# A four-layer block on eight cores: the first LoRA layer's seams and its diagonal root reordered, and the rope layer's query, key and value products in three bf16 parts

### What is the reference?

```python
x = x + 0.5 * _L0_ffn_ref(_layernorm(x), gate_w, W1, W2, W3, Ws1, Ws2, Ws3)  # 16 experts, top 4
x = x + _L0_attn_ref(_layernorm(x), w_atten, w_proj)       # causal, rope, 16 heads of 16
x = x + 0.5 * _L0_ffn_ref(_layernorm(x), ...)              # same weights again
x = x + 0.5 * _L1_ffn_ref(_layernorm(x), W, gate_w, A, B)  # LoRA, 8 experts, top 2, rank 16
x = x + _L1_attn_ref(_layernorm(x), Wq, Wk, Wv, Wo)        # landmark mask, window 128
x = x + 0.5 * _L1_ffn_ref(_layernorm(x), W, gate_w, A, B)

def _L1_ffn_ref(x, W, gate_w, A, B):
    probs = softmax(x @ gate_w.T)
    topk_w, topk_idx = top_k(probs, 2)
    topk_w = topk_w / sum(topk_w)
    wmat = 16.0 * scatter(topk_w, topk_idx)
    return x @ W.T + sum_e(wmat[e] * (x @ A[e].T) @ B[e])
```

### Which lines change?

The rope layer's query, key and value weights are split into bf16 high and low parts, in chunks 20, 21 and 22 of the first MoE layer (high by ScalarE, low by VectorE), and its input too; its fp32 products become three bf16 ones. VectorE's low parts of the values move ahead of the first row maximum. At the end of both attentions TensorE's adding of x, transposing of y and projecting stand in another order, without the warming products there. The second MoE layer holds back four chunks instead of five for the end, where they run tile by tile. The first LoRA layer gets its root through the diagonal; its routing compares logits instead of exponentials; x enters its output by a product with twice the identity, so that the next layer's statistics read that sum directly from PSUM, with x copied out by ScalarE. The squared norms come from the variances. The other hunks rename semaphores, count the roots and give PSUM banks.

```diff
-HELD = 2, 5
+HELD = 2, 4
+QKV_AT = 20, 21, 22
...
+        def ln_diagonal(dve, S, src, ready, order, scale=1):
+
+
+            def root_diagonal_of(k, q):
+                dve.wait_ge(ln_root, roots_by(S) - NT + 1 + k)
+                nc.vector.tensor_scalar(root_diagonal[q], ident, root_of(q), None, ALU.mult).then_inc(S["xn"], 1)
+
+            for k, q in enumerate(order):
+                ready(k)
+                link(nc.vector.bn_stats(tile(stats, q, 6), src[q]))
+                link(nc.vector.bn_aggr(tile(mv, q, 2), tile(stats, q, 6)))
+                nc.vector.tensor_scalar(var_eps[:, q:q + 1], mv[:, 2 * q + 1:2 * q + 2], scale * scale * EPS, None,
+                                        ALU.add).then_inc(ln_var, 1)
+                if k:
+                    root_diagonal_of(0, order[0])
+                nc.vector.tensor_scalar(tile(xn, q), src[q], mv[:, 2 * q:2 * q + 1], None, ALU.subtract).then_inc(S["xn"], 1)
+            root_diagonal_of(1, order[1])
+
+        def scaled_tile(pe, S, psT, q):
+            pe.wait_ge(S["xn"], (2, 4)[q])
+            for k in range(KT):
+                tp = nc.tensor.matmul(tile(psT[q], k, P), xn[:, q * D + k * P:q * D + (k + 1) * P], root_diagonal[q],
+                                      start=True, stop=True, skip_group_check=True)
+            tp.then_inc(S["tp"], 1)
...
+        def take_high_tiles(act, S, psT, then):
+            for q in range(NT):
+                act.wait_ge(S["xn"], q + 1)
+                nc.scalar.activation(tile(x, q), psY[q], ACT.Copy, scale=0.5).then_inc(then["x_new"], 1)
+                act.wait_ge(S["tp"], q + 1)
+                nc.scalar.activation(by_tile_hi[:, q], psT[q][:, 0:KT * P].rearrange("p (k c) -> p k c", k=KT),
+                                     ACT.Copy).then_inc(S["xtf"], 1)
...
+                if S is moe[0] and n in QKV_AT:
+                    dve.wait_ge(made_by_scalar, QKV_AT.index(n) + 2)
+                    at = qkv_part(QKV_AT.index(n))
+                    nc.vector.tensor_tensor(qkv_lo[:, at], w_("qkv0")[:, at], qkv_hi[:, at], ALU.subtract).then_inc(vector_split, 1)
...
+                    act.wait_ge(ld_wm, 16)
+                    at = qkv_part(QKV_AT.index(n))
+                    nc.scalar.activation(qkv_hi[:, at], w_("qkv0")[:, at], ACT.Copy).then_inc(made_by_scalar, 1)
...
+            if n > 2:
+                pe.wait_ge(S["P"], last)
+                add_x(C.order[0])
             transpose_P(last)
             if n > 2:
                 transpose_y(0, C.finish[0])
-            keep_warm(WARM_WEIGH, bank[3])
+            pe.wait_ge(S["P"], units)
+            add_x(C.last_tile)
             weigh(last - 1)
-            pe.wait_ge(S["P"], units)
-            add_x()
+            transpose_y(n - 2, C.finish[n - 2])
+            weigh(last)
             if n > 2:
                 project(0, C.finish[0])
-            transpose_y(n - 2, C.finish[n - 2])
-            weigh(last)
+            transpose_y(n - 1, C.finish[n - 1])
             project(n - 2, C.finish[n - 2])
-            transpose_y(n - 1, C.finish[n - 1])
             project(n - 1, C.finish[n - 1])
...
+            def x_low(q):
+                dve.wait_ge(S["xtf"], q + 1)
+                nc.vector.tensor_tensor(by_tile_lo[:, q], rope_psT[q][:, 0:KT * P].rearrange("p (k c) -> p k c", k=KT),
+                                        by_tile_hi[:, q], ALU.subtract).then_inc(S["x_low"], 1)
+
+            x_low(0)
...
+            x_low(1)
...
+                dve.wait_ge(S["v_hi"], NT)
+                for q in range(NT):
+                    val, hi, lo = values(q)
+                    nc.vector.scalar_tensor_tensor(lo, val, root_of(q), hi, ALU.mult, ALU.subtract).then_inc(S["v_lo"], 1)
...
-            w = w_("qkv0").rearrange("p (k n) -> p k n", k=KT)
-
-            def product(ps, q, k, cols):
-                return nc.tensor.matmul(ps, xT(q, k), w[:, k, cols], start=(k == 0), stop=(k == KT - 1))
-
-            pe.wait_ge(ld_wm, 16)
+            def products(ps, q, high, cols, last):
+
+                for k in range(KT):
+                    for xs, w in ((xT_hi, qkv_hi), (xT_hi, qkv_lo)) if high else ((xT_lo, qkv_hi),):
+                        part = w.rearrange("p (k n) -> p k n", k=KT)[:, k, cols]
+                        mm = nc.tensor.matmul(ps, tile(xs, NT * k + q, P), part, start=(high and k == 0 and w is qkv_hi),
+                                              stop=last and k == KT - 1, skip_group_check=True)
+                return mm
+
+            queries_keys, its_values = slice(0, 2 * D), slice(2 * D, 3 * D)
+            pe.wait_ge(vector_split, 3 + len(QKV_AT))
             transpose_tile(pe, S, rope_psT, 0)
             keep_warm(WARM_TILE)
             pe.wait_ge(S["xtf"], 1)
-            product(QK[0], 0, 0, slice(0, 2 * D))
+            products(QK[0], 0, True, queries_keys, False)
+            pe.wait_ge(S["x_low"], 1)
+            products(QK[0], 0, False, queries_keys, True).then_inc(S["qk"], 1)
             transpose_tile(pe, S, rope_psT, 1)
-            product(QK[0], 0, 1, slice(0, 2 * D)).then_inc(S["qk"], 1)
-            pe.wait_ge(S["xtf"], KT)
-            for k in range(KT):
-                mm = product(QK[1], 1, k, slice(0, 2 * D))
-            mm.then_inc(S["qk"], 1)
-            for q in range(NT):
-                for k in range(KT):
-                    mm = product(tile(psV, q), q, k, slice(2 * D, 3 * D))
+            for high in (True, False):
+                mm = products(tile(psV, 0), 0, high, its_values, not high)
+            pe.wait_ge(S["xtf"], NT)
+            products(QK[1], 1, True, queries_keys, False)
+            pe.wait_ge(S["x_low"], NT)
+            products(QK[1], 1, False, queries_keys, True).then_inc(S["qk"], 1)
+            for high in (True, False):
+                mm = products(tile(psV, 1), 1, high, its_values, not high)
             mm.then_inc(S["v"], 1)
...
-            ln_vector(dve, S, [tile(x, q) for q in range(NT)], ready, normalise=False)
-            for q in range(NT):
-                dve.wait_ge(S["xn"], q + 1)
-                nc.vector.scalar_tensor_tensor(junk[q], tile(xn, q), 1.0, tile(xn, q), ALU.mult, ALU.mult,
-                                               accum_out=sqn[:, q:q + 1]).then_inc(S["sq"], 1)
-            take_xT(nc.vector.tensor_copy, dve, S, mark_psT, 1)
+            ln_vector(dve, S, [psUp[q][:, 0:D] for q in range(NT)], ready, normalise=False, scale=2)
+            nc.vector.tensor_scalar(sqn, variances(NT), float(D), None, ALU.mult).then_inc(S["sq"], 1)
             root_ready(dve, S)
             for q in range(NT):
                 nc.vector.tensor_scalar(ones_root[q], c_("ones"), root_of(q), None, ALU.mult).then_inc(S["ones_root"], 1)
+            take_xT(nc.vector.tensor_copy, dve, S, mark_psT, 1)
...
+                act.wait_ge(S["xn"], NT)
+                nc.scalar.activation(tile(x, q), psUp[q][:, 0:D], ACT.Copy, scale=0.5).then_inc(lora[0]["x_new"], 1)
...
             pe.wait_ge(S["ones_root"], NT)
             for q in range(NT):
                 mm = nc.tensor.matmul(psMean, ones_root[q], tile(xn, q), start=(q == 0), stop=(q == 1))
             mm.then_inc(S["mean"], 1)
+            pe.wait_ge(S["xtf"], KT)
+            pe.wait_ge(lora[0]["x_new"], NT)
...
-                ln_tiles(dve, S, ln_src, ready, 2)
+                ln_diagonal(dve, S, ln_src, ready, range(NT), 2)
...
             dve.wait_ge(S["logits"], 1)
-            logits = te(psL[:, 0:n * LE])
-            link(nc.vector.tensor_reduce(most, logits, axis=AX, op=ALU.max, negate=True))
-            nc.vector.tensor_tensor(most, most, rstd[:, 0:n], ALU.mult).then_inc(S["most"], 1)
-            dve.wait_ge(S["exp"], 1)
+            for q in range(n):
+                link.free(nc.vector.max(tile(top, q, LE), tile(psL, q, LE)))
+            link(nc.vector.tensor_copy(lg, psL[:, 0:n * LE]))
+            if S is lora[0]:
+                nc.vector.tensor_scalar(most, te(top)[:, :, 0], -1.0, None, ALU.mult).then_inc(S["most"], 1)
+            else:
+                nc.vector.scalar_tensor_tensor(most, te(top)[:, :, 0], -1.0, rstd[:, 0:n], ALU.mult, ALU.mult).then_inc(S["most"], 1)
...
+            other, own_ = te(lg).unsqueeze(2).broadcast_to(shape), te(lg).unsqueeze(3).broadcast_to(shape)
...
-            for q in range(n):
-                link.free(nc.vector.max(tile(top, q, LE), tile(lexp, q, LE)))
             link(nc.vector.tensor_tensor(equal, other, own_, ALU.is_equal))
-            link.free(nc.vector.tensor_tensor(total, te(top)[:, :, 0], te(top)[:, :, 1], ALU.add))
             link.free(nc.vector.tensor_tensor(both[:, :, :, 0], other, own_, ALU.is_gt))
             link(nc.vector.tensor_tensor(both[:, :, :, 1], equal, lower, ALU.mult))
-            link.free(nc.vector.reciprocal(total, total))
+            dve.wait_ge(S["exp"], n)
+            link.free(nc.vector.tensor_scalar(total, second, 1.0, None, ALU.add))
```

(86 more changed lines are left out.)

17 lines of the change are left out of this document (6 added, 11 removed).

### What does the profiler show before the change?

How to read it: one execution, slowest core, us unless ns; L and a number is a source line. 1 busy time by engine, 2 the same in 40 slices (tenths; PEclk the granted TensorE clock), 3 DMA queues, 4 the chain that set the end, 5 groups by cost and what they waited for, 6 DMA issues and landing times.

```text
span 198.6 us, 4255 instructions; the slowest of 8 cores (197.2 to 198.6 us)
## 1 busy us (share of the span) xinstructions
PE 181.7 (92%) x1596; PEld 140.1 (71%) x1604; DVE 135.6 (68%) x372; ACT 106.5 (54%) x249; POOL 64.4 (32%) x96
## 2 busy tenths in 40 slices
PE   7699899999997999898999999999999887898883
PEld 2378788888885454677588888888887646357651
DVE  1587879766768679998458468555557478788552
ACT  2359787767543587998445244424335204579320
POOL 0399999999980105000110000000000114700010
PEclk9889999999999999999999999999999999999999
DMA  5999996999300000000000000000000000000000
GB/s 76 274 278 342 309 272 192 237 264 279 138 3 0 0 0 0 5 0 3 3 2 0 3 0 0 3 0 0 5 0 0 3 0 0 0 0 3 5 0 26
DMA packets 4772, 13.54 MB, mean 68 GB/s; under 512 B 656, under 2 KB 1296, under 8 KB 4624
## 3 DMA queue, kind: packets, MB, share of 16 engines
q1 hardware_dynamic: 4752, 13.27, 23.3%
HBM read 13.14 MB, written 0.13 MB: 67 GB/s over the span
## 4 chain that ended last, share of the span: by engine, by line
PE 70%; DVE 14%; ACT 8%; issue 4%; DMA 2%; POOL 1%; SPq 0%; DVEq 0%; ACTq 0%; POOLq 0%
PE pp L595 31%; PE pp L647 15%; PE pp L322 4%; PE pp L1072 3%; ACT scratch L821 3%; ACT scratch L830 2%; DVE scratch L787 2%; DMA x<-in_x 2%; PE pp L1404 2%; DVE nmax L781 2%; PE pp L946 1%; PE pp L857 1%; PE pp L887 1%; PE pp L572 1%; PE pp L904 1%
## 5 line engine op out<-in xcount | busy, mean ns | idle before, releaser
L1470 POOL TENSOR_TENSOR w_lo<-scratch,w_hi 128x256 bf16<-128x256 f32 x70 | 49.9, 749 | 2.1 <-ACT w_hi L1494 2.1
L595 PE MATMUL pp<-xT_hi,w_hi 128*128 128x256 bf16 x200 | 50.1, 274 | 0.4 <-DVE QKT L409 0.3
L595 PE MATMUL pp<-xT_lo,w_hi 128*128 128x256 bf16 x200 | 49.5, 273 | 0.0
L595 PE MATMUL pp<-xT_hi,w_lo 128*128 128x256 bf16 x200 | 42.1, 273 | 0.0
L531 ACT ACTIVATE silu<-pp 128x256 f32<-128x256 f32 x50 | 18.9, 379 | 30.5 <-PE pp L595 30.4
L409 DVE TENSOR_TENSOR QKT<-silu,pp 128x256 f32<-128x256 f32 x44 | 18.5, 420 | 21.3 <-ACT silu L531 21.1
L284 POOL TENSOR_TENSOR lnt<-lnt 128x2 f32<-128x2 f32 (+1 forms) x5 | 3.4, 681 | 90.4 <-DVE lnt L298 60.1
L647 PE MATMUL pp<-w_hi,ghi 128*128 128x256 bf16 x100 | 27.2, 272 | 1.0 <-DVE glo L421 0.8
L647 PE MATMUL pp<-w_hi,glo 128*128 128x256 bf16 x100 | 27.2, 272 | 0.0
L647 PE MATMUL pp<-w_lo,ghi 128*128 128x256 bf16 x100 | 27.2, 272 | 0.0
L421 DVE TENSOR_TENSOR glo<-g,ghi 128x256 bf16<-128x256 f32 x50 | 26.5, 530 | 0.9 <-ACT ghi L540 0.5
(11 more groups left out here) (200 smaller groups left out, 291.2 us busy)
## 6 DMA issues: line engine op xcount, KB each, us to landing
scratch<-in_wall SPq DMA_DIRECT2D x25, 384.0 KB, 7.2
wm<-in_wmisc SPq DMA_DIRECT2D x1, 2312.0 KB, 13.7
cf<-in_const_f SPq DMA_DIRECT2D x1, 353.0 KB, 6.1
x<-in_x SPq DMA_DIRECT2D x2, 128.0 KB, 3.1
cb<-in_const_bf SPq DMA_DIRECT2D x1, 224.0 KB, 6.3
out<-x_own SPq DMA_DIRECT2D x1, 128.0 KB, 1.7
cf<-in_const_f SPq DMA_DIRECT2D x1, 72.0 KB, 3.8
gate<-in_gate SPq DMA_DIRECT2D x1, 16.0 KB, 5.8
```

Source lines behind the costliest of these rows:

```text
L595: return nc.tensor.matmul((h1(c), h3(c))[m], w[:, at], xs[:, k * SEQ:(k + 1) * SEQ], start=first, stop=last, skip_group_check=(c == 0 or S ...
L1470: nc.gpsimd.tensor_tensor(w_lo[:, at], tile(w_stage[c % STAGES], m), w_hi[:, at], ALU.subtract).then_inc(w_lo_done, 1)
```

### How fast was the old version?

| what | value |
|---|---|
| time, median of 3 runs | 199.71 us (199.35 to 199.91) |
| the profiled execution's own time | 200.5 us |
| its span, slowest core (6) | 198.6 us (all cores 197.2 to 198.6) |
| mean granted clock, core 6 / the others | 0.991 / 0.998 to 1.000 |
| TensorE busy | 181.7 us, 92% |
| VectorE busy | 135.6 us, 68% |
| ScalarE busy | 106.5 us, 54% |
| GpSimd busy | 64.4 us, 32% |
| weight DMA | over by the slice that ends at 54.6 us |

### What was expected?

With TensorE 92% busy, the prediction took the time to be set at seams where other engines hold it up. Its terms, 2.0 + 0.5 - 0.4 - 0.3 - 1.2 = +0.6 us, gave 200.2 us, range 198.9 to 201.4.

### Faster or slower?

Change in run time: +1.9%.

| what | before | changed |
|---|---|---|
| time, median | 199.66 us (199.35 to 199.91, 4 runs) | 203.99 us (4 runs, the three used for the ratio 202.93 to 203.99) |
| ratio to before | | 1.0189 (95%: 1.0154 to 1.0224) |
| the profiled execution's own time / its span | 200.5 / 198.6 us | 202.93 / 201.1 us |
| median span of the dies | 197.7 and 197.5 us | 199.1 and 199.6 us |

The account below looks back on a forecast made before the run.

Parts of the forecast that it names:

- faster case: End of the first MoE layer: VectorE runs far enough ahead to hide three splits; cost 2.0 us shrinks to 0.6, time 198.8.
- The splits push the end of the MoE layer back by about 2.0 us: First MoE layer, chunks 20 to 22: conversions and subtracts delay the last low parts and both output tiles, about 2.0 us.
- The rope seam costs 0.5 us: Rope layer's start: tile 1's low part stands ahead of VectorE's rotation of tile 0, +0.5 us.
- The gains in the attention: Attention: values' low parts moved into an idle gap and the reordered end give back 0.4 us.
- Holding four chunks, not five, removes 0.3 us of waiting: End of the second MoE layer: holding four chunks instead of five removes about 0.3 us of waiting.
- Routing and the later diagonal cancel, and the mean product comes 1.2 us earlier: LoRA seam: routing overlap and later diagonal come out even; x's updates leave the path, mean product 1.2 us earlier.
- The sum: Whole kernel: 2.0 + 0.5 - 0.4 - 0.3 - 1.2 = +0.6 us, so 200.2 us.

### Why the prediction came out wrong

The prediction was +0.6 us, 200.2 us, with a range of 198.9 to 201.4. (199.71 + 0.6 is 200.3, and its faster case, with 0.6 in place of 2.0, gives 198.9 and not 198.8.) The direction was right; the size was far off. The kernel took 203.99 us and became 1.89% (3.8 us) slower.

The main cause is the splitting of the rope layer's weights for the three-part products, at the end of the first MoE layer. With the rope layer back in fp32 and no splits, and everything else changed, the kernel took 0.9962 of the time before; with the splits it took 1.0189, and 1.0132 on another chip. That is 1.7 to 2.3%, or 3.4 to 4.5 us. With VectorE's three low parts of the weights moved to GpSimd and nothing else, it took 1.0034. With the first LoRA layer and its seams put back instead, it still took 1.0143.

Two steps failed: the mean product did not come 1.2 us earlier, and the sum had no term for TensorE's clock. Step by step, in cores at full clock:

- *The splits push the end of the MoE layer back by about 2.0 us.* Right: from the silu of chunk 20 to the rope layer's first statistics 10.40 us became 12.63, and VectorE waited for ScalarE's conversion before each subtract, as forecast.
- *The rope seam costs 0.5 us.* Right: from those statistics to the rotation of tile 0 4.51 us became 4.97. The gains in the attention, forecast as 0.4 us, were 0.36 up to the next statistics.
- *Holding four chunks, not five, removes 0.3 us of waiting.* Right by itself: with the rope layer in fp32 the stretch from tile 0's statistics of the second MoE layer to tile 1's of the LoRA layer took 54.05 us against 54.39 before. In the change it took 54.33. The other 0.28 us were lost at the seam into the second MoE layer, where ScalarE's second high part waited 0.64 us instead of 0.36; the cause of that stays open.
- *Routing and the later diagonal cancel, and the mean product comes 1.2 us earlier.* This failed, by 1.4 us: from tile 1's statistics to the mean product 12.19 us became 12.40. With the LoRA part put back as before the stretch took 12.37, so the LoRA part itself brought nothing where 1.2 was forecast, and 0.18 came from elsewhere. Behind the routing 1.02 us were gained, near the forecast. What was mis-sized is the diagonal's price: it was put even with the routing's gain, which was 0.62, and was over twice that. Routing began 5.00 us after tile 1's statistics, 3.32 with the LoRA part as before. Tile 0's transposes wait 1.12 us for a diagonal that VectorE makes after tile 1's statistics, and TensorE, in order, then keeps tile 1's ready transposes behind tile 0's products. With both tiles transposed first the stretch shrank to 11.66 us, and the ratio was 1.0067 beside 1.0132 for the unaltered change.
- *The sum.* It had no term for TensorE's clock. In the changed kernel's slowest profiled core the granted clock fell to 0.50 right behind waits of 0.98 and 1.21 us at the MoE layer's end and behind the 1.12 us one of the LoRA seam, and that core took 2.25 us longer than one that kept its clock. Not every core falls, but the time is that of the slowest of eight. The Trainium skill, TensorE: Matmul & The Clock Gate, section "What's actually happening", describes two levels of the clock, 1.2 and 2.4 GHz, the lower being that of an idle array. The products 0.21 us apart instead of 0.11 agree with the lower one, though TensorE was at work between these waits.

In numbers: a core at full clock lost 1.91 us, about half of the 3.8. The rest goes with the clock. With the same waits filled by idle products the ratio was 1.0095. Its interval (1.0063 to 1.0126) overlaps that of the change repeated (1.0093 to 1.0172), but the clocks over all runs point the same way: a mean clock of 0.990 or less was seen in 25 of 64 cores of the change, in 5 of 56 with the waits filled and in 31 of 240 before. So the kernel before had such cores too, and with the new waits they were about three times as frequent. Why one core falls and another with the same waits doesn't stays open. With the LoRA part as before the waits of 0.98 to 1.21 us at the MoE layer's end stayed, and in its profile none of the eight cores fell there.

The condition under which it would have been faster, VectorE running ahead so that the splits hide, did not hold: it waited for ScalarE before each of them.

### What carries over to other kernels?

Work put into "idle" time of an engine is priced by the last iterations of the loop: here ScalarE and VectorE, 54% and 68% busy on average, feed one another and had no slack left where the loop's last results are awaited. Where one operand needs a late result (here a diagonal), look at what the in-order engine puts between it and its next tile. And a new TensorE wait of 1 us can cost more than itself on eight cores, since some core may lose its clock behind it; what a wait costs should be counted in the slowest core.

### What did the runs show of the hardware?

- The granted clock fell to 0.50 behind waits of only 1.0 to 1.2 us, and one fall cost 0.90 us at the MoE layer's end and 1.34 at the LoRA seam. It was seen in 3 of 8 cores at the MoE end in each of two profiles of the change, in 1 and 3 cores at the LoRA seam, and at neither place in any core with those waits filled by products 0.22 us apart. Such a wait doesn't always bring a fall. In the profile with the LoRA part as before, no core fell at the MoE end, and the kernel before has a wait of 1.15 us in its LoRA layer behind which no core fell.
- The clock also has a value between the two: 0.81, for 4 to 15 us early in the first MoE layer, in six of eight cores of the change's second profile. The products there are 0.13 us apart instead of 0.11.
- VectorE and GpSimd hold each other up. With the low parts of the weights moved to GpSimd, beside its 128x512 subtracts (1.15 to 1.34 us each), VectorE's 128x256 subtract of two SBUF operands went from 0.42 to as much as 1.37 us, while its multiply with one operand from PSUM stayed at 0.41. The Trainium skill, SBUF — State Buffer, section "Who interferes with whom", says that a VectorE instruction with two SBUF inputs contends with a GpSimd instruction that reads SBUF, and that the port pair they share is an exclusive lock; the trace agrees.
- Three bf16 products in place of one fp32 did not shorten the seam. With the transposes between, TensorE's query, key and value products took 4.34 us (66.75 to 71.09, core 5 of the change at full clock) instead of 5.49 (64.25 to 69.74, core 5 before), but VectorE's rotation sets the pace, 6.54 us before and 6.53 after.
